# One Newton chain for both layer norms, and the turned input, queries and third key block in other units

**Profiler page.** How to read it: one execution, slowest core, us unless ns; L and a number is a source line. 1 busy time by engine, 2 the same in 40 slices (tenths; PEclk the granted TensorE clock), 3 DMA queues, 4 the chain that set the end, 5 groups by cost and what they waited for, 6 DMA issues and landing times.

```text
span 606.3 us, 13829 instructions
## 1 busy us (share of the span) xinstructions
PE 529.6 (87%) x5918; PEld 465.8 (77%) x5918; DVE 420.7 (69%) x1086; ACT 196.6 (32%) x381; POOL 147.7 (24%) x114
## 2 busy tenths in 40 slices
PE   4787789798989899989989898989998998968965
PEld 4677678677978788778977797878877997757854
DVE  4944857668686768767686868676876867676643
ACT  2432344224422343153322442234315332231211
POOL 0504410407040512233040704051222404050010
PEclk9858899898999899998999899989999899997897
DMA  6720002002000200011000200020000000000000
GB/s 218 260 69 1 1 2 71 2 1 70 2 1 36 72 1 3 36 36 36 2 36 1 70 2 2 37 70 2 3 36 1 1 3 36 2 0 2 2 36 35
DMA packets 12629, 19.64 MB, mean 32 GB/s; under 512 B 3541, under 2 KB 3541, under 8 KB 12569
## 3 DMA queue, kind: packets, MB, share of 16 engines
q1 hardware_dynamic: 9928, 13.52, 6.9%
q10 hardware_dynamic: 2640, 5.24, 2.4%
HBM read 14.57 MB, written 4.19 MB: 31 GB/s over the span
## 4 chain that ended last, share of the span: by engine, by line
PE 68%; DVE 18%; ACT 8%; DMA 3%; issue 3%; POOL 0%; SPq 0%; ACTq 0%; DVEq 0%; POOLq 0%
PE fill L1008 38%; PE s_exp L1169 10%; PE o_ps L1108 7%; ACT prob L607 3%; PE s_exp L1168 3%; DVE qk_masked L742 3%; DVE qk_masked L740 2%; PE turn L1155 2%; DMA xbo_pair<-in_L_xattn_Wo_dram 2%; ACT xn L538 2%; DVE actT_lo L707 2%; DVE top L903 2%; DVE cT_lo L707 2%; PE turn L1114 1%; PE fill L1083 1%
## 5 line engine op out<-in xcount | busy, mean ns | idle before, releaser
L607 ACT ACTIVATE prob<-s_exp 128x1024 f32<-128x1024 f32 x64 | 65.7, 1027 | 165.6 <-PE s_exp L1169 165.4
L433 POOL TENSOR_TENSOR k_top<-qk,chan_mask 128x1024 fp32r<-128x1024 f32 x32 | 65.1, 2034 | 211.8 <-ACT qk L516 174.4
L903 DVE TENSOR_REDUCE top<-s_max 128x16 f32<-128x1024 f32 x64 | 78.0, 1219 | 34.6 <-PE s_max L1124 34.6
L1169 PE MATMUL s_exp<-qk_masked 64*128 64x128 f32 x1024 | 94.0, 302 | 0.0
L1169 PEld LDWEIGHTS s_exp<-qk_masked 64*128 64x128 f32 x1024 | 80.7, 192 | 1.1
L1108 PEld LDWEIGHTS o_ps<-v_blk,prob 128*64 128x64 f32 x2048 | 65.8, 139 | 17.8 <-issue 9.2
L1108 PE MATMUL o_ps<-v_blk,prob 128*64 128x18 f32 x2048 | 72.1, 213 | 4.7 <-ACT prob L607 4.6
L472 POOL TENSOR_TENSOR x_y<-x_y,bf_row 128x512 f32<-128x512 f32 x16 | 20.0, 1272 | 201.9 <-DVE x_y L803 182.8
L1168 PE MATMUL s_exp<-shift,pick 64*128 64x128 bf16 x512 | 59.0, 220 | 6.2 <-DVE shift L916 6.1
L516 ACT ACTIVATE qk<-fill,bqk 128x256 f32<-128x256 f32 x64 | 28.6, 473 | 103.4 <-PE fill L1008 103.4
L740 DVE TENSOR_TENSOR qk_masked<-qk,chan_mask 128x1024 f32<-128x1024 f32 x32 | 48.6, 1520 | 11.7 <-ACT qk L516 11.7
(11 more groups left out here) (182 smaller groups left out, 1224.5 us busy)
## 6 DMA issues: line engine op xcount, KB each, us to landing
x_in<-in_x_dram SPq DMA_DIRECT2D x8, 512.0 KB, 3.6
c_in<-in_ctx_dram SPq DMA_DIRECT2D x8, 512.0 KB, 3.5
out_dram<-x_y SPq DMA_DIRECT2D x7, 512.0 KB, 2.7
qk<-in_L_xattn_Wk_dram ACTq DMA_DIRECT2D x1, 1024.0 KB, 5.0
qk_masked<-in_L_xattn_Wq_dram ACTq DMA_DIRECT2D x1, 1024.0 KB, 6.1
v_blk<-in_L_xattn_Wv_dram ACTq DMA_DIRECT2D x1, 1024.0 KB, 9.5
xbo_pair<-in_L_xattn_Wo_dram ACTq DMA_DIRECT2D x1, 1024.0 KB, 12.1
x_y<-in_L_ffn_W_dram ACTq DMA_DIRECT2D x1, 1024.0 KB, 14.7
```

The costliest lines, as they stand in the source:

```text
L433: nc.gpsimd.tensor_tensor(k_top[b % 2][:], k_sb[par][:, :, toks].unsqueeze(2).broadcast_to([P, KC, M, S]), chan_mask[:].unsqueeze(1).unsqu ...
L607: nc.scalar.activation(prob[:].rearrange("p a b c n -> p (a b c n)"), s_exp[:].rearrange("p a b c n -> p (a b c n)"), ACT.Exp, scale=SCALE)\
L903: nc.vector.tensor_reduce(top[:, :, 0:2 * M], s_max[:].rearrange("p r k m s -> p r (k m) s"), AX.X, ALU.max)\
L1169: last = mm(dst, k_chan[b % 2][rows, kb, 2 * mp:2 * mp + 2].rearrange("p m s -> p (m s)"), q_par[b % 2][rows, kb].rearrange("p a s -> p (a ...
```

**Old kernel.**

| what | value |
|---|---|
| median of three runs | 607.86 us (607.44 to 610.55) |
| the profiled execution's own time | 608.12 us |
| its span in the trace | 606.3 us |
| granted TensorE clock, mean | 0.938 |
| TensorE matmuls busy | 529.6 us (87%) |
| TensorE weight loads busy | 465.8 us (77%) |
| VectorE busy | 420.7 us (69%) |
| ScalarE busy | 196.6 us (32%) |
| GpSimd busy | 147.7 us (24%) |
| the chain that ended last | TensorE 68%, VectorE 18%, ScalarE 8%, DMA 3%, issue 3% |

**Reference program.**

```python
def block(x, ctx):
    q = interfere(proj(layernorm(x), Wq)); k = interfere(proj(ctx, Wk)); v = interfere(proj(ctx, Wv))
    # 16 heads, 8 dims, 4 channels m; interfere mixes the channels of a head
    scores = einsum('bhqdm,bhkdm->bhqkm', q, k) / sqrt(8)
    out = einsum('bhqkm,bhkdm->bhqdm', softmax(scores, axis=3), v)
    x = x + out @ Wo.T + bo
    h = layernorm(x)
    lora = select_by_gate(h @ A[:r].T @ B[:, :r].T for r in (8, 16, 32, 64))   # top 1 of 4
    return x + h @ W.T + b + lora
```

**Patch.** In iterations 1 to 6, the statistics of the first norm move from unit 0 to unit 1, and its Newton steps (for 1/sqrt) from unit 1 to unit 2, where one chain on four columns serves both norms; the second norm's own chain in unit 3 goes. ScalarE applies the first norm at the end of unit 2 instead of unit 1. The transposes of the normed input (x0, x1) go from unit 3's first slot to its second, both query fills into unit 4, the third key block (k2) from unit 4 to unit 3's first slot. The masking of block 2's queries and keys goes from unit 2 to unit 3.

```diff
-    SLOTS = ((("o0",), ("v1",), ("c0", "c1"), ("x0", "x1"), ("q1",), ("h0", "h1"), ("k3",), ("f2",)),
-             (("v0",), ("o1",), ("k0", "k1"), ("q0",), ("k2",), ("f0", "f1"), ("xt0", "xt1"), ("f3",)))
+    SLOTS = ((("o0",), ("v1",), ("c0", "c1"), ("k2",), ("q0",), ("h0", "h1"), ("k3",), ("f2",)),
+             (("v0",), ("o1",), ("k0", "k1"), ("x0", "x1"), ("q1",), ("f0", "f1"), ("xt0", "xt1"), ("f3",)))
...
-                    if u == 1 and it.prep:
+                    if u == (1 if it is ZERO else 2) and it.prep:
                         act.wait_ge(fill_done, it.done(it.names[0]))
                         ln_apply(0, g + 1, x_sb, xn)
...
+            def both_rstd(g):
+                for which, n in ((0, g + 1), (1, g - 1)):
+                    dve.wait_ge(aggr_done[which], (n + 1) * TT)
+                    dve.wait_ge(normed[which], n * TT)
+                v, r, t = var[:], rstd[:], half_vr2[:]
+                step, count = newton_both, (g - 1) * NEWTON_STEPS
...
+                for which in range(2):
+                    nc.vector.scalar_tensor_tensor(minus_mr[:, which], mv[:, which, :, 0], -1.0, rstd[:, which],
+                                                   ALU.mult, ALU.mult).then_inc(rstd_done[which], 1)
...
-                if u == 0:
+                if u == 0 and it is ZERO or u == 1 and it is not ZERO:
                     dve.wait_ge(x_loaded, (g + 2) * 16)
                     ln_stats(0, g + 1, x_sb)
                 elif u == 1:
...
                 elif u == 2 and it.post:
                     x1_made(it, "o0", "o1")
                     ln_stats(1, g - 1, x1)
-                elif u == 3 and it.post:
-                    ln_rstd(1, g - 1)
+                    both_rstd(g)
...
-                odd = it is ZERO and b == BG - 1
+                odd = b == BG - 1 if it is ZERO else b == 1 and it.prep
                 if u % 2 != odd or (b == BG - 1 and not it.prep):
                     return
```

More of the change, by code:

```diff
@@ L310, in xattn_ffn @@
         newton_step = [sem(f"newton_step{i}") for i in range(2)]
+        newton_both = sem("newton_both")
         rstd_done = [sem(f"rstd_done{i}") for i in range(2)]
@@ L646, in ln_rstd @@
                 v, r, t = var[:, which, js], rstd[:, which, js], half_vr2[:, which, js]
-                step, count = newton_step[which], n * NEWTON_STEPS + before * NEWTON_STEPS
+                step = newton_step[which]
+                count = (n - (NG - 2) + before if which == 1 else n) * NEWTON_STEPS
                 nc.vector.tensor_scalar(v, mv[:, which, js, 1], LN_EPS, None, ALU.add).then_inc(step, 1)
@@ L662, in ln_rstd @@
                     .then_inc(rstd_done[which], 1)
+            def both_rstd(g):
[4 more added lines that the diff above has]
+                step, count = newton_both, (g - 1) * NEWTON_STEPS
+                nc.vector.tensor_scalar(v, mv[:, :, :, 1], LN_EPS, None, ALU.add).then_inc(step, 1)
+                dve.wait_ge(step, count + 1)
+                nc.vector.tensor_scalar(t.bitcast(I32), v.bitcast(I32), 1, None, ALU.logical_shift_right).then_inc(step, 1)
+                dve.wait_ge(step, count + 2)
+                nc.vector.tensor_scalar(r.bitcast(I32), t.bitcast(I32), -1.0, RSQRT_GUESS, ALU.mult, ALU.add).then_inc(step, 1)
+                dve.wait_ge(step, count + 3)
+                for k in range(NEWTON):
+                    nc.vector.tensor_tensor(t, r, r, ALU.mult).then_inc(step, 1)
+                    dve.wait_ge(step, count + (3 * k + 4))
+                    nc.vector.scalar_tensor_tensor(t, t, -0.5, v, ALU.mult, ALU.mult).then_inc(step, 1)
+                    dve.wait_ge(step, count + (3 * k + 5))
+                    nc.vector.scalar_tensor_tensor(r, t, 1.5, r, ALU.add, ALU.mult).then_inc(step, 1)
+                    dve.wait_ge(step, count + (3 * k + 6))
+                for which in range(2):
+                    nc.vector.scalar_tensor_tensor(minus_mr[:, which], mv[:, which, :, 0], -1.0, rstd[:, which],
+                                                   ALU.mult, ALU.mult).then_inc(rstd_done[which], 1)
             def layer_norm(which, n, src, tiles=BOTH, before=0):
```

**Forecast.** TensorE was taken to pace the six inner groups. Idle gains and new gaps about cancel; clock gains of 1.5 us less 1.0 us leave 0.5 us a group, 3 us over six: 604.5 us, range 598 to 611.

**After the run.** The kernel now needs 2.9% more time.

The changed kernel took 627.21 us, the median of four runs (622.83 to 629.23), against 609.14 us for the kernel before, now also of four runs (607.44 to 610.55). The ratio is 1.0288, with a 95% interval of 1.0223 to 1.0353: slower, by about 18 us, where 3 us of gain were forecast. The profiled execution took 626.62 us, its span is 624.8 us, and the mean granted TensorE clock fell from 0.938 to 0.919.

A forecast was written before the change was run, and what follows sets the result against it.

The forecast's parts named there:

- the sum: Per inner group: idle gains and new gaps about cancel; clock 1.5 us won, 1.0 us lost; net 0.5 us.
- The joint chain's place: Unit 2, behind the second norm's statistics: next maximum perhaps about a microsecond late, mostly covered by the third key block.
- The gain at the keys: Unit 2, first two key blocks: about 1.5 us of TensorE gap and another 1.5 us of slow stretch won.
- The 1.75 us: Unit 2, 24 key matmuls behind the gap: 4.60 us against 2.85 us later, read as lost to a lower clock.
- The gap ahead of the queries: From unit 3's masks and low halves on VectorE before the queries: a new TensorE gap of about 1.7 us.
- 0.3 us of new gaps: Before the scores: a new TensorE gap of 0.3 us a group.
- The clock: TensorE's lower clock after idling: 1.5 us a group won at the keys, 1.0 us lost at the queries.
- The rival forecast for slower: Keys keep their low clock, queries also lose 1.75 us behind the new gap: 618 us; chance of slower 0.16.
- the VectorE work saved: One of two Newton chains, 2.5 us, goes; counted as nothing because VectorE has slack at its old places.

**Why the prediction was wrong.**

The forecast was 604.5 us, faster by 3; measured were 627.21 us. The main cause is one that the sum did not hold: the joint Newton chain was put where GpSimd multiplies queries and keys by their masks, and each small VectorE step that begins during such a product ends only with it. In six groups this cost 19.7 us.

- **The joint chain's place was mis-sized; this step failed.** The prediction said that the next row maximum may start about a microsecond late behind the chain, and that the third key block would mostly cover it; its sum held nothing for this. It took the chain's 2.5 us from the old places, where GpSimd rested or had finished. In the new place the chain took 5.82 us: steps of 0.97, 1.82 and 0.97 us, each ending within 0.03 us of the end of a GpSimd product. TensorE had the third key block and a weighted sum to do, then stood still for 3.0 us a group. With GpSimd's products made to wait until the chain or the masks behind it were done, and nothing else touched, the chain took 2.53 us and the kernel 604.01 us. The 3.29 us saved in the chain are just the 3.29 us by which unit 2 shortened; six groups make 19.7 of the 22.8 us by which the inner groups of the two kernels differ.
- **The gain at the keys was right.** With the first norm out of the way, TensorE's wait for the context's low halves fell from 1.9 to 0.5 us a group, and the 24 key matmuls, 4.60 us at a granted clock of 0.63 before, ran in 3.1 us at 1.00: 1.4 and 1.5 us, as forecast. The 1.75 us that the prediction first read as lost there were a little too many. The 2.85 us that it compared with are a row of the chain that begins 0.25 us behind the first matmul of its block.
- **The gap ahead of the queries was rightly sized, but hidden.** Forecast were 1.7 us. In the changed kernel TensorE waited 0.3 us there at most. Behind the 3.0 us gap it ran the transposes and scores ahead of the queries at a granted clock of 0.66 (in the group shown), and this slow work filled the time. From the transpose of the row maxima to the first query it took 4.94 us. With the products moved it took 4.97 us, the scores ran at 1.00 and the gap came out, at 1.6 us. The first mask product took 1.22 us there and not the 1.99 that the prediction quoted, so part of the good size may be luck.
- **The sum dropped half a microsecond.** 1.5 us of gap won at the keys against 1.7 and 0.3 us of new gaps leave 0.5 us lost a group. The prediction let them cancel, and 0.5 us a group was its whole net gain. By its own terms it came out at no change (and 3 us off 607.86 would be 604.9, not 604.5).
- **The clock came back in another place.** The prediction gave 1.0 us a group back at the queries. In the changed kernel the first 24 queries took 3.1 to 3.5 us in five of six groups and 4.65 in one; the slow stretches stood behind the new gap (0.66) and, in five of six groups, in unit 7, which took 7.0 us instead of 5.5. With the products moved, unit 7 took 5.5 to 5.6 us everywhere, and in four of six groups the queries behind the 1.6 us gap took 4.6 us instead of 3.1. That is 1.0 us a group on average, a mean of 1.5 and nothing that met the estimate by luck. Outside unit 2 the inner groups of this kernel and the changed one differ by only 3 us, the slow stretches included. So the clock did not start the loss.
- **The rival forecast for slower was another one**: slow keys and slow queries, 618 us. The keys were at full clock in all six groups, and the queries were slow in one. The side was right, the reason was not.
- **Putting the two chains back into places without GpSimd's products, with the new order of fills kept, gave 604.88 us.** So the new order is worth about 4 us (2 to 5.5 by the interval) against the 608.7 us of the kernel before, timed beside it. Joining the chains, undisturbed, gave 604.01 us, no gain that can be told from this: the prediction rightly counted nothing for the VectorE work saved.

The timelines of the kernel before had the warning. In unit 2 the first mask product on VectorE, begun at 341.61 us, took 1.99 us where it takes about 1.2 undisturbed, while GpSimd was at a product from 341.47 to 342.52 us. In unit 6, again beside GpSimd, it took 1.84 us, and the smaller mask product behind it 2.38 instead of 0.68. The second norm's chain, of 0.16 us a step, began at 349.24 us, after GpSimd's last product had ended at 348.05:

```profile
341.47 1.05 POOL L438 TENSOR_TENSOR q_top<-qk,par_mask 128x512 fp32r<-128x512 f32 x1
...
347.01 1.04 POOL L438 TENSOR_TENSOR q_top<-qk,par_mask 128x512 fp32r<-128x512 f32 x1
```

The prediction called the long mask product "disturbed" and did not ask what the same stretch would do to fourteen small steps in a row.

The Trainium skill's page "SBUF — State Buffer", section "Who interferes with whom", has a rule for this: a VectorE instruction with two SBUF inputs (beside a GpSimd instruction that reads SBUF), or in a mode that uses both port pairs, shares a pair with GpSimd, and whichever begins first keeps it for its whole instruction. This case's traces agree, with the steps held to the end of a product at 1.82 us instead of 0.16. They agree on the other side of that rule too: the statistics, which read only one SBUF tensor, took 1.27 to 1.28 us beside a GpSimd product and 1.28 in unit 0 of the kernel before, with GpSimd at rest.

What stays open is why the slow clock falls in unit 7 in some groups and in unit 4 in others, with the same work in front of them. With only the products for block 3 moved, TensorE waited the same 1.6 us ahead of the queries in all six groups, and the queries took 3.1 us in each, so the length of that gap alone does not decide it. No run isolated the cause.

**What to carry to other kernels.**

Before moving a chain of small VectorE instructions, lay GpSimd's timeline over the new place: the cost of a step is not its own 0.16 us but the rest of the GpSimd instruction that it meets, up to 1.8 us here, and it is paid again at each new GpSimd instruction. When GpSimd's work is not needed at once, let it wait for the chain; one semaphore wait, ahead of the products for block 3, turned 627 us into 603. Removing work from an engine that had slack gained nothing that these runs can tell, while the place of the rest cost 19.7 us.

**What the runs showed of the hardware.**

A VectorE step on 128 x 4 elements with two inputs, 0.16 us by itself, took 1.82 us beside a GpSimd product of 128 x 1024 that took 1.90. The integer shift, with one input, was held alike: 0.97 us instead of 0.17 under a product of 1.04. Row maxima (1.22 to 1.23 us), statistics (1.27 to 1.28) and splits with an input from PSUM (1.28 to 1.29) kept their times beside such products.

A second surprise is that a slow TensorE stretch need not stand at the same place in equal groups: the kernel with all products moved had unit 4 at 10.7 us (granted clock 0.84) in four groups and 9.18 us (1.00) in two. The kernel before had slow keys in all six groups, 4.5 to 5.5 us instead of 3.1. With that gap shortened and the products moved, the keys were fast, and the queries were slow in four groups. So in these kernels the gain at one such stretch was in part paid back at another.
